# Values behind the tables, the node half of W3 ahead of the messages, and layer norms by row block, in a four-layer graph network

### What does this kernel compute?

```
n = 384; src, dst: 6144 edges, sorted by dst
# first graph layer, on xn = layernorm(x)
out = xn @ Wv + bv                                    # the values
e   = concat(xn[src], xn[dst]) @ Ww + bw              # 1024 wide, 8 heads
w   = leaky_relu(e) @ Wa + ba                         # one logit per edge and head
mat = full(-inf); mat[:, src, dst] = w                # 8 tables of 384 x 384
y   = elu(softmax(mat) @ out) + xn;   x += norm(y) * gamma + beta
# first feed-forward layer: 8 experts, top 2
# second graph layer, on xn = layernorm(x)
h   = mish(concat(xn[src], xn[dst], edge_attr) @ W1 + b1)
m   = mish(h @ W2 + b2)
agg = segment_sum(m, dst)
u   = mish(concat(xn, agg) @ W3 + b3)
x  += norm(xn + u @ W4 + b4) * gamma + beta
# then: quantized feed-forward, attention layer, mixture of experts,
#       relational graph layer (two norms inside), Sinkhorn-routed experts
```

### What was edited?

1. First layer: the weights of the tables are loaded first, the last two of their blocks when the first turn is done, and Wv after them; TensorE forms the tables and then the values, and VectorE takes the values in behind the first tile's addition. The writes of logits stand up to 12 tiles behind the gathers instead of 7, and come back to 7 towards the end.
2. Second layer: the half of W3 that meets the nodes is loaded and multiplied behind the attribute product of the first block, and kept with b3 in the place of the source rows; behind the aggregation only the half that meets the sum is left. GpSimd gathers the source rows of two blocks, then adds five destination rows, then goes on in turns. The attributes are prepared one block earlier, and the attribute product of the third block stands behind the messages of the first.
3. Layer norms: moments, power and scaling go by row block, with three powers of one column instead of one of three; TensorE turns each row block when it is there.

```diff
 W = {}                                  # order of the loads
+for k in range(6):
+    W["ww", k] = stream(a["L0_gnn_Ww"][k * P:(k + 1) * P, :].unsqueeze(1), 1, (table_g, 6 if k < 4 else 12))
+plan.append("late_weights")
 for c in range(2):
     W["wv", c] = stream(node_rows(a["L0_gnn_Wv"], c), 2, (value_g, NT))
-for k in range(6):
-    W["ww", k] = stream(a["L0_gnn_Ww"][k * P:(k + 1) * P, :].unsqueeze(1), 1, (table_g, 6 if k < 4 else 12))
...
 plan.append("edges1")
-for c in range(4):
-    W["w3", c] = stream(node_rows(a["L1_gnn_W3"], c), 2, (mish_g, ET + KT))
+for c in range(2):
+    W["w3", c] = stream(node_rows(a["L1_gnn_W3"], c), 2, (mish_g, KT))
+plan.append("messages1")
+for c in range(2, 4):
+    W["w3", c] = stream(node_rows(a["L1_gnn_W3"], c), 2, (mish_g, ET + 2 * KT))
...
+            def late_weights():                       # SyncE
+                sp.wait_ge(turned, KT)
                 for k, slot in late_ww.items():
                     sp.dma_start(slot, a["L0_gnn_Ww"][k * P:(k + 1) * P, :]).then_inc(x_loaded, 16)
...
             def deviations(n):                        # GpSimd
                 for _ in range(n):
-                    done[0] += 1
-                    pool.wait_ge(var_ready, done[0])
-                    step(pool.tensor_tensor(rstd[:, :], varp[:, :], half[:, :], ALU.pow), rstd_ready)
+                    for t in range(NT):
+                        done[0] += 1
+                        pool.wait_ge(var_ready, done[0])
+                        step(pool.tensor_tensor(rstd[:, t:t + 1], varp[:, t:t + 1], half[:, t:t + 1], ALU.pow), rstd_ready)
...
+            placed = 0
             for e in range(ET + LATE0):
                 if e < ET:
                     gather_rows(e)
-                if e >= LATE0:
-                    place_logits(e - LATE0)
+                while placed <= e - max(LATE0, min(2 * RING0, 3 * RING0 - e // 4)):
+                    place_logits(placed)
+                    placed += 1
...
             pool.wait_ge(rows0_written[0], 32 * NT)
-            for n in range(ET + BEHIND1):
+            for n in range(2 * SUB):
+                gather_sources(n)
+            pool.wait_ge(rows0_written[1], 32 * NT)
+            for n in range(2 * SUB - BEHIND1):
+                add_destinations(n)
+            for n in range(2 * SUB, ET + BEHIND1):
                 if n < ET:
                     gather_sources(n)
-                if n == BEHIND1:
-                    pool.wait_ge(rows0_written[1], 32 * NT)
-                if n >= BEHIND1:
-                    add_destinations(n - BEHIND1)
+                add_destinations(n - BEHIND1)
...
+            def moments(src, t):                      # VectorE
+                step(dve.bn_stats(stats[:, :], src[:, t, :]))
+                step(dve.bn_aggr(mv[:, t, :], stats[:, :]))
+                step(dve.tensor_scalar(varp[:, t:t + 1], mv[:, t, 1:2], EPS, None, ALU.add), var_ready)
             def norm(src, dst, signal=None):
-                for t in range(NT):
-                    step(dve.bn_stats(stats[:, :], src[:, t, :]))
-                    step(dve.bn_aggr(mv[:, t, :], stats[:, :]))
+                moments(src, 0)
+                for t in range(NT):
+                    if t + 1 < NT:
+                        moments(src, t + 1)
+                    dve.wait_ge(rstd_ready, NT * norms[0] + t + 1)
+                    step(dve.tensor_scalar(dst[:, t, :], src[:, t, :], mv[:, t, 0:1], rstd[:, t:t + 1], ALU.subtract, ALU.mult), signal)
                 norms[0] += 1
-                step(dve.tensor_scalar(varp[:, :], mv[:, :, 1], EPS, None, ALU.add), var_ready)
-                dve.wait_ge(rstd_ready, norms[0])
-                for t in range(NT):
-                    step(dve.tensor_scalar(dst[:, t, :], src[:, t, :], mv[:, t, 0:1], rstd[:, t:t + 1], ALU.subtract, ALU.mult), signal)
...
-            values(0, 0, "L0_gnn_bv")                 # ahead of the table sums
...
                 if p < PAIRS:
                     leaky(2 * p)
+                if p == 0:
+                    values(0, 0, "L0_gnn_bv")
+                    dve.wait_ge(small_loaded, 16 * N_SMALL)
...
             def affine(src, layer, gain, add=None, shift=None, signal=None):
                 for t in range(NT):
-                    step(dve.bn_stats(stats[:, :], src[:, t, :]))
-                    step(dve.bn_aggr(mv[:, t, :], stats[:, :]))
+                    moments(src, t)
+                    step(dve.scalar_tensor_tensor(src[:, t, :], src[:, t, :], mv[:, t, 0:1], row(layer, gain), ALU.subtract, ALU.mult))
...
+            def known_part(m):
+                dve.wait_ge(mish_g, m + 1)
+                dve.tensor_scalar(known[:, m, :], bank[m][:, 0:NODES], b3c[:, m:m + 1], None, ALU.add).then_inc(m_in, 1)
...
                 for t in range(NT):
                     table_row(w * NT + t)
-                if w == 0:
-                    attr_low(1)
-            for i in range(-2, NB + 1):
-                z_in, z_out, m_now = i + 2 < NB, 0 <= i + 1 < NB, 0 <= i < NB
+                attr_low(1 + w)
+            for s in range(SUB):
+                add_attr(0, s)
+            dve.wait_ge(rows0_written[0], 32 * NT)
+            for m in range(KT):
+                known_part(m)
+            for s in range(SUB):
+                mish_out(("z", 0, s))
+            attr_low(3)
+            for s in range(SUB):
+                add_attr(1, s)
+            for i in range(NB + 1):
+                z_in, z_out, m_now = i + 2 < NB, i + 1 < NB, i < NB
                 for s in range(SUB):
                     if m_now:
                         take_turned(i, s)
                 if z_in:
                     add_attr(i + 2, 0)
...
             def turn(src):                            # TensorE
-                pe.wait_ge(nodes_ready, NT * (turns[0] + 1))
-                for k in range(KT):
-                    for t in range(NT):
+                for t in range(NT):
+                    pe.wait_ge(nodes_ready, NT * turns[0] + t + 1)
+                    for k in range(KT):
                         last = pe.transpose(bank[k][:, t * P:(t + 1) * P], src[:, t, k * P:(k + 1) * P], ident[:, :])
...
             turn(xn)
-            values(("wv",), value_g)
...                                                     # the 12 table products
-            pe.wait_ge(small_loaded, 16 * N_SMALL)
-            pe.wait_ge(v_ready, NT)
-            pe.wait_ge(wa_r, HEADS)
+            values(("wv",), value_g)
...
-            for i in range(-2, NB + 1):
+            for s in range(SUB):
+                attr_product(0, s)
+            arrived("w3", 0)
+            arrived("w3", 1)
+            for m in range(KT):
+                pe.wait_ge(z_sum, ET + m + 1)
+                product(bank[m][:, 0:NODES], lambda k: weight(("w3",), k)[:, m * P:(m + 1) * P], lambda k: xT[:, k, :], KT, mish_g)
+            for s in range(SUB):
+                attr_product(1, s)
+            arrived("w2", 0)
+            arrived("w2", 1)
+            for i in range(NB + 1):
                 for s in range(SUB):
-                    if 0 <= i < NB:
+                    if i < NB:
                         turn_hidden(i, s)
                 for s in range(SUB):
-                    if i + 2 < NB:
+                    if 0 < i and i + 2 < NB:
                         attr_product(i + 2, s)
-                    if 0 <= i < NB:
+                    if i < NB:
                         message(i, s)
+                for s in range(SUB):
+                    if i == 0:
+                        attr_product(2, s)
...
             turn(y)
-            for c in range(4):
-                arrived("w3", c)
+            arrived("w3", 2)
+            arrived("w3", 3)
             for m in range(KT):
-                product(bank[m][:, 0:NODES], lambda k: weight(("w3",), k)[:, m * P:(m + 1) * P],
-                        lambda k: xT[:, k, :] if k < KT else yT[:, k - KT, :], 2 * KT, mish_g)
+                product(bank[m][:, 0:NODES], lambda k: weight(("w3",), KT + k)[:, m * P:(m + 1) * P], lambda k: yT[:, k, :], KT, mish_g)
```

More of the change, by code:

```diff
@@ L244, in build @@
         cpl = holdf[:, 2816:2816 + 2 * NODES].rearrange("p (t n) -> p t n", t=NT)
+        known = node_rows1[:, 0, :, :].rearrange("p t n -> p (t n)").rearrange("p (m n) -> p m n", m=KT)
         qsum = sb("qsum", [P, 2, 12])
@@ L421, in message_at @@
         def message_at(kind, b, s):
-            return SUB * b + s + 1 if kind == "m" else ET + s + 1
+            return KT + {"m": SUB * b, "u": ET}[kind] + s + 1
         def mish_place(kind, b, s):
@@ L445, in _, with layer0 @@
                 sp.dma_start(dst[:, :], a[name]).then_inc(edges_loaded, 16)
-            def layer0():
+            def late_weights():
+                sp.wait_ge(turned, KT)
                 for k, slot in late_ww.items():
                     sp.dma_start(slot, a["L0_gnn_Ww"][k * P:(k + 1) * P, :]).then_inc(x_loaded, 16)
+            def layer0():
                 for w in range(2):
```

(65 more changed lines are left out.)

### What did one profiled run look like?

One profiled execution on the slowest core, in us unless ns is written; L12 is line 12 of the kernel. 1 busy time (PEld: TensorE's weight loads), 2 busy tenths in 40 slices (PEclk: granted clock), 3 DMA queues, 4 the chain that ended last, 5 costly groups with the idle time before them and its releaser, 6 DMA issues.

```text
span 1775.3 us, 17903 instructions
## 1 busy us (share of the span) xinstructions
PE 1431.3 (81%) x5793; PEld 883.4 (50%) x5794; DVE 856.2 (48%) x1785; ACT 580.8 (33%) x1236; POOL 407.3 (23%) x330
## 2 busy tenths in 40 slices
PE   6798882649899997579999985588575979978699
PEld 3344441537676665235555552355244634864244
DVE  2377775653212113267666644775676123661342
ACT  1055441601111101267777631443161200421000
POOL 1377771000000000544445000332000002830000
PEclk9899996759999999789999998799686989998899
DMA  8777776113666442654446001122000345520122
GB/s 296 283 253 250 254 254 246 45 30 127 229 220 205 143 142 89 159 113 91 96 95 158 1 24 44 63 80 97 0 23 14 132 152 194 162 70 24 47 72 89
DMA packets 117799, 225.02 MB, mean 127 GB/s; under 512 B 13392, under 2 KB 56016, under 8 KB 116960
## 3 DMA queue, kind: packets, MB, share of 16 engines
q1 hardware_dynamic: 78192, 117.03, 19.2%
q0 software_dynamic: 29952, 88.30, 18.1%
q10 hardware_dynamic: 9584, 18.79, 3.2%
HBM read 205.79 MB, written 18.28 MB: 126 GB/s over the span
## 4 chain that ended last, share of the span: by engine, by line
PE 59%; DVE 15%; issue 11%; DMA 5%; POOL 5%; ACT 5%; DVEq 0%; POOLq 0%; SPq 0%; ACTq 0%
PE bank L1699 21%; PE bank L1951 8%; PE bank L2232 5%; PE bank L2190 5%; PE bank L1964 4%; POOL edge_rows L597 2%; PE bank L1751 2%; DMA edge_rows<-edge_destination_rows,dstc 2%; PE bank L1985 2%; DVE work L1360 1%; PE bank L1682 1%; PE bank L1799 1%; PE bank L1861 1%; ACT eh L740 1%; POOL big L644 1%
## 5 line engine op out<-in xcount | busy, mean ns | idle before, releaser
L585 POOL TENSOR_TENSOR rstd<-varp,half 128x3 f32<-128x3 f32 x12 | 11.4, 949 | 855.2 <-DVE varp L1014 560.3
L1699 PE MATMUL bank<-wring,hold 128*128 128x512 f32 x384 | 176.6, 606 | 7.5 <-DVE hold L1335 7.5
L1699 PE MATMUL bank<-wring,xT 128*128 128x512 f32 x288 | 131.0, 614 | 3.1 <-ACT xT L681 3.1
L1699 PEld LDWEIGHTS bank<-wring,hold 128*128 128x128 f32 x384 | 73.6, 194 | 89.1 <-issue 74.2
L1682 PE MATMUL bank<-ident,xn 128*128 128x128 f32 x96 | 22.5, 425 | 99.2 <-DVE xn L1017 99.2
L1280 DVE SCALAR_TENSOR_TENSOR big<-bank,b1e,big 128x128 f32<-128x128 f32 (+1 forms) x64 | 24.6, 384 | 154.4 <-ACT big L772 154.4
L723 ACT ACTIVATE leak<-bank 128x512 f32<-128x512 f32 x96 | 52.1, 595 | 139.5 <-PE bank L1852 139.5
L1699 PEld LDWEIGHTS bank<-wring,xT 128*128 128x128 f32 x288 | 56.6, 198 | 75.0 <-issue 70.4
L1861 PE MATMUL bank<-leak,wsel 128*8 128x256 f32 x384 | 89.8, 388 | 0.4 <-DVE logit L1077 0.4
L2232 PE MATMUL bank<-wring,xT 128*128 128x512 f32 x192 | 87.5, 602 | 0.0
L627 POOL DMA_INDIRECT ring<-message_destination_rows,dstc x48 | 82.0, 1709 | 19.3 <-issue 14.3
(11 more groups left out here) (335 smaller groups left out, 3185.9 us busy)
## 6 DMA issues: line engine op xcount, KB each, us to landing
wring<-in_L_ffn_W SPq DMA_DIRECT2D x64, 512.0 KB, 4.8
more<-in_L_ffn_W SPq DMA_DIRECT2D x48, 512.0 KB, 5.5
wring<-in_L_ffn_experts SPq DMA_DIRECT2D x16, 512.0 KB, 4.4
wring<-in_L_gnn_W SPq DMA_DIRECT2D x12, 512.0 KB, 5.1
pair_logits<-leak ACTq DMA_DIRECT2D x3, 1536.0 KB, 15.8
pair_logits_odd<-leak ACTq DMA_DIRECT2D x3, 1536.0 KB, 20.4
big<-pair_logits SPq DMA_DIRECT2D x3, 1536.0 KB, 13.2
edge_rows<-pair_logits_odd SPq DMA_DIRECT2D x3, 1536.0 KB, 16.4
```

The source lines that it names most:

```text
L1699: last = pe.matmul(out, lhs(k), rhs(k), start=(k == 0), stop=(k == n - 1))
```

### What were the times without the change?

| | |
|---|---|
| timed, median of 3 | 1783.53 us (1781.39 to 1789.85) |
| profiled execution | 1776.97 us, span 1775.3 us |
| PE (matmul) busy | 1431.3 us, 81% |
| VectorE (DVE) busy | 856.2 us, 48% |
| ScalarE (ACT) busy | 580.8 us, 33% |
| GpSimd (POOL) busy | 407.3 us, 23% |
| chain that ended last | PE 59%, DVE 15%, issue 11%, DMA 5%, POOL 5%, ACT 5% |

### What was expected?

Three stretches change, each bounded by something else: first layer 12 us, norms 13, second layer 10.4 and 4. Their sum, about 40 us off 1783.5 us, gave a predicted 1743 us, range 1728 to 1760.

### Faster or slower?

New time over old: 0.9852, so faster.

The kernel after takes 1758.3 us (median of four runs, 1757.42 to 1768.66) against 1784.62 us before, a ratio of 0.9852 with a 95% interval of 0.9824 to 0.9881: 26 us off, where about 40 us had been forecast. Its profiled execution has a span of 1757.3 us. The profiled execution of the kernel before was faster than all its timed ones, so the two traces lie only 18.0 us apart; they are used for stages and not for the whole.

The account below looks back on a forecast made before the run.

Parts of the forecast that it names:

- Norms: All layer norms: eight of twelve transposes run earlier, about 1.9 us saved in each; about 13 us in all.
- the other five that the sum counted: Norms: the rest of the six norms behind the first that can gain about 1.9 us each.
- the four affine norms: Norms with an affine part: each loses some 0.4 us, counted against the norms' gain of about 13 us.
- the two turns of y: Transposes of y: about 1.5 us saved in each, counted in the norms' gain of about 13 us.
- The worry about three powers of GpSimd in a row: Norms: powers one after another on the path, part of the slower case, about 1797 us; chance of slower 0.03.
- First layer: Values (10.35 us) move behind the tables, so destination rows land earlier; about 12 us with the faster first norm.
- the fill of the pair tables leaves room for little more: First layer: fill done at 60.04 us, rows land just behind it; room for little more than about 12 us.
- The later placing of logits: First layer's edge stage: logits written later; the forecast gave it nothing in the sum.
- Second layer: Half of W3 moved into TensorE's wait, 10.4 us, and earlier first messages, 4 us.
- half of W3: Second layer: half of W3's 20.89 us moves to where TensorE waits 18.13 us for the attributes; 10.4 us saved.
- the 4 us that the earlier start was to bring: Second layer: first messages start some 8 us earlier; only 4 us counted, as VectorE's addition waits behind four messages.

Follow-up runs that it names:

- both orders mended: Changed kernel with the third block's attribute products ahead of the first messages and the fourth block's attributes prepared before the first round's additions: 1745.35 us, ratio 0.9763.
- the load alone mended: Changed kernel with only the fourth block's attributes prepared earlier, the third block's products still behind the first four messages: 1759.27 us, ratio 0.9839.
- the mended kernels: Changed kernel with the third block's products put back ahead of the messages, alone (1751.19 us) or with the fourth block's attributes prepared earlier (1745.35 us).
- all five kernels with the new norms: Norms alone in the kernel before (1769.29 us), changed kernel (1758.3), and it with products ahead (1751.19), early preparation (1759.27) or both (1745.35).
- all three with the old ones: The kernel before (1784.62 us), and it with the first layer's part alone (1779.2 us) or the second layer's part alone (1779.85 us).

### Why the forecast held in direction, and where its sum failed

**What made the kernel faster.** Three parts, each measured alone in the kernel before: the norms by row block took 13.6 us off (interval 8 to 19), the values behind the tables 7.1 us (3 to 11), and the second layer's rearrangement 5.2 us (0 to 10, so by the time alone it could be nothing). Together that is about the 26 us measured, of some 40 us forecast.

**Norms: 13 us forecast, 13.6 us measured.** The forecast was that eight of a norm's twelve transposes run while later row blocks are still being scaled, 1.9 us saved per norm. From the first moments to the first product the second layer's norm took 9.47 us before (693.55 to 703.02 us) and 7.70 us after (689.41 to 697.11 us), 1.77 us less, and the other five that the sum counted gained as much. Two smaller terms stood beside it: the four affine norms lost their 0.4 us each, but of the two turns of y, counted at 1.5 us each, that of the aggregated sum gained hardly anything (4.53 us from the end of the aggregation to W3 before, 4.38 us after), and that of the relational layer 1.05 us (11.40 to 10.35 us from the first moments to the first product). Read from the traces these terms come to about 10.4 us, not 13 us, and TensorE's clock takes from them in one place and adds in another (below). So the agreement of 13.6 us with 13 us is partly luck. The worry about three powers of GpSimd in a row was no loss: they run beside the moments, as the timeline of the kernel after shows for the second layer's norm.

```profile
691.79 0.84 POOL L600 TENSOR_TENSOR rstd<-varp,half 128x1 f32<-128x1 f32 x1 [0.59 <-DVE varp L1031]
692.26 0.70 DVE L1029 BATCH_NORM_STATS2 stats<-x 128x6 f32<-128x512 f32 x1
692.28 1.11 PE L1720 MATMUL bank<-ident,xn 128*128 128x128 f32 x4 [5.01 <-DVE xn L1040]
...
694.00 2.17 PE L1720 MATMUL bank<-ident,xn 128*128 128x128 f32 x8 [0.61 <-DVE xn L1040]
...
697.11 1.19 PE L1738 MATMUL bank<-wring,xT 128*128 128x512 f32 x1 [0.93 <-ACT xT L700]
```

What the forecast left out is TensorE's clock behind the norms. The six table products of the second layer took 20.8 us in every kernel with the old norms and 23.1 to 23.5 us in every one with the new: the granted clock was 1.00 in their first 5.1 us before and 0.50 after, so the 1.77 us of the norm ahead of them was more than given back. Before, TensorE had turned all twelve tiles in one piece of 2.82 us and the products followed 0.77 us later; now it works in two pieces with a pause and starts the products sooner. Behind the norm of the relational layer it went the other way: the granted clock was 0.50 in the first 5 us of its 60 products before and 0.65 after, and they took 53.5 us instead of 54.7 us. The Trainium skill, page "TensorE: Matmul & The Clock Gate", section "Part 1: The HAM clock gate", names two clocks, 1.2 and 2.4 GHz, set by how busy the engine has been; the 0.50 and 1.00 of the rows agree.

**First layer: right in kind, 12 us forecast, 7.1 us measured.** The forecast was that the edge stage starts earlier by the values' 10.35 us and by the gain of the norm ahead of them, 12 us in all. The values came out of the way, but the tables did not start 1.9 us earlier with the faster norm: they started 1.1 us later, at 18.44 us, after a wait of 4.11 us for the tables' weights. Four blocks of Ww have to be there where two of Wv had been enough. The tables then took 43.69 us, where 48 of the 60 products of before would be 41.4 us, as their first pieces were slow: nine in 5.96 us, against nine in 3.78 us before. So GpSimd's first gather of destination rows moved from 72.68 to 65.74 us, 6.9 us and not 12 us. That the fill of the pair tables leaves room for little more was not put to the test, as the rows came later than it. The last edge tile was turned 5.1 us earlier. The later placing of logits, which had got nothing in the sum, shows no gain: from the first to the last turned tile the edge stage took 193.6 us before and 195.6 us after. As the same stage took up to 200.2 us in a variant of the changed kernel that differs only in the second layer, a gain of a few us could not have been seen.

**Second layer: wrong, 14.4 us forecast and 5.2 us measured.** Of the 14.4 us, 10.4 us were half of W3, moved from behind the aggregation, and 4 us an earlier start of the messages. The half of W3 was rightly sized: from its first product to W4's it is 26.9 us before (1058.31 to 1085.21 us) and 16.5 us after (1058.85 to 1075.36 us), the 10.4 us of the sum. With this part alone the saving was 8.0 us; the granted clock was 0.54 in the first 5.2 us there and 1.00 in the kernel after. The step that failed is the 4 us that the earlier start was to bring. The forecast was that the first block's messages start 8 us earlier, and that VectorE's next addition, which waits for an attribute product behind four messages, takes back half of it. Neither size held. Counted from the layer's first table product, the messages started only 2.3 us earlier (53.9 us behind it instead of 56.2 us; 6.2 us earlier with this part alone). And VectorE stood for 15.71 us, so that the second block started 8.9 us later than before and the aggregation ended 6.6 us later. With this part alone it ended only 1.1 us later, and with the norms alone 2.7 us later: 2.8 us appear only with both.

The traces show where the parts add up: with all three parts the second block starts 6.1 us later behind the first table product than with this part alone. The tables take 2.5 us more (23.4 instead of 20.8 us), the moved half of W3 1.3 us (13.4 instead of 12.1 us, at a mean granted clock of 0.78 instead of 0.87), the four messages 1.2 us (16.89 instead of 15.70 us, at 0.83 instead of 0.89), and ScalarE's wait for a load of attributes 1.0 us (3.31 instead of 2.27 us). So 5 us of the late second block go with a lower clock.

Work that VectorE could have done lay ready behind the addition: the sines of the second block were done at 757.8 us, and their first product with the block was formed at 769.03 us. The Trainium skill, page "PSUM — Partial Sum Buffer", section "Engine vs sequencer instructions", calls VectorE's queue strictly first in, first out; the timeline agrees with its 15.71 us.

With the products alone put ahead of the messages the second block came 7.4 us sooner. What was left was a second wait that the forecast had not seen: VectorE prepared the fourth block's attributes only at the end of the round, so the next load started at 771.63 us, took 5.21 us and held up ScalarE for 4.79 us. With both orders mended the kernel took 1745.35 us (ratio 0.9763, interval 0.9723 to 0.9803), 13 us less than the changed kernel. That this is within 2 us of the forecast's 1743 us is in part chance, as the first layer and the terms of the norms still fall short there. With the load alone mended, it took 1759.27 us: no gain is seen in the time, and 3.3 us at the second block in the trace. So the main cause of the missing gain is the place of the third block's attribute products (with them ahead of the messages the aggregation ends 7.3 us sooner behind the first table product), with the late load behind it (3.5 us more); the first layer's 5 us are the rest. The tables' 2.5 us at the lower clock are lost in the mended kernels too.

What stays open is why the clock is low behind the new turn in some places and less in others, and whether keeping TensorE at work through the norm would bring its 2.5 us back; that was not tried.

### What carries over to other kernels?

When work is moved into a gap, look at what is issued behind it on every in-order engine that waits for something of that engine: a product worth 1.2 us, issued behind four messages of 16.89 us, held up VectorE for 15.71 us and took back much of what the filled gap had saved. A wait that is removed uncovers the next (here a load whose buffer was freed late), so follow the chain one block further before counting a head start. And take a norm's saving from the end of the products behind it, not from their start, as the clock can take some of it back (2.5 us behind one norm here) or add to it (1.2 us behind another).

### What did the hardware show that was not expected?

- In the second graph layer the shorter norm cost TensorE its clock: the table products behind it took 23.1 to 23.5 us in all five kernels with the new norms and 20.8 us in all three with the old ones. Ahead of the relational layer the same change helped: its products took 53.5 us in those five and 54.6 to 54.7 us in those three.
- A power on GpSimd of one column took 837 ns on average (36 of them), one of three columns 949 ns (12 of them): a third of the width saves 12%.
- The stage of the first layer's edges, with the same program, took 193.6 us in the kernel before, 193.3 us with the norms alone and 202.1 us with the second layer alone. Differences of the whole time of 10 us between profiled executions can come from there, and the cause was not looked for.
